# Routing choices spread in another order, masks of one job moved, and two later steps moved, in a fused two-layer kernel

## Chip, cores, metric

One Trainium2 chip, one core. The metric is the device time of one execution in microseconds (us). A difference of 0.3% (1.2 us here) is about what a measurement of this kernel can tell from no change.

## What is computed

Two transformer-like layers on an input of 2 x 1024 x 128 in float32, each of the four blocks followed by a residual and a layer norm. Layer 0 is a time-decay attention (a scan) and an fp8 product. Layer 1 is a long convolution block (done here by transforms and products of spectra) and then the part that this change touches, a mixture of experts over two rounds:

```python
logits = _gelu(xf @ w_r1 + b_r1) @ w_r2 + b_r2
top_p, top_i = jax.lax.top_k(probs, K)            # K = 2 of 8 experts
top_p = top_p / jnp.sum(top_p, axis=-1, keepdims=True)
...
for _ in range(NUM_ITER):                         # 2 rounds
    ctx = jnp.concatenate([integrated, v], axis=-1)
    shared_ctrl = _gelu(ctx @ w_s1 + b_s1) @ w_s2 + b_s2
    x_shared, v_shared = _inl(shared_ctrl, integrated, v, mu)
    ...
    hidden = _gelu(jnp.einsum('tc,tch->th', ctx_e, w1) + b1)
    ctrl = jnp.einsum('th,tho->to', hidden, w2) + b2
    x_r, v_r = _inl(ctrl, x_e, v_e, mu)           # weighted by top_p, summed over K
    ...
    halt = jax.nn.sigmoid(_gelu(x_next @ w_h1 + b_h1) @ w_h2 + b_h2)
    refined = _gelu(x_next @ w_f1 + b_f1) @ w_f2 + b_f2
    integrated = integrated + halt * refined * integration_weight
```

## The kernel before

The sequence is cut into 4 chunks of 512 tokens (2 batches x 256). Tokens lie along the free axis, features on the 128 partitions. The first part (to about 118 us) does layer 0 and the start of the convolution; its order is not touched. The second part works through eight jobs, `JOBS = ((0, 0), (0, 1), (1, 0), (2, 0), (1, 1), (3, 0), (2, 1), (3, 1))`, each a pair of chunk and round, with the rest of the convolution of chunks 1 to 3 laid between them.

Names used below, with the lines of the profile:

- **TensorE** (PE), **ScalarE** (ACT) and **VectorE** (DVE) each run a list written out by hand. The function `order` is the list for TensorE and ScalarE alike: each of the two runs it with its own version of each step. VectorE's list stands at the end of its block. GpSimd (POOL) does only small powers.
- `ring`: four PSUM banks that the steps take in turn, by numbers that `numbers()` counts. A product that takes number n waits until ScalarE has read number n - 4 (the semaphore `kept`).
- `turn(c)`: transposes of the normalised chunk c (L1344; waits for `xall`, L165). `route_hidden(c)`, `logits(c)` (L1357, L1359): the router; ScalarE copies the result to `lg` (L1501). `pick(c)` on VectorE (L1595 to L1611) finds the two best experts (`topb`) and the gap of their logits.
- `spread(c)`: products that repeat each token's choice over the partitions: k = 0 and 1 the first and second choice (L1369), k = 2 the two choices on one half each, the mixed pair's (L1372), and the gap's tanh (L1378). ScalarE makes the tanh `tg` (L1505), copies the three choices (`xtm` L1508, `idxm` L1512), and makes two weights `cpair` (L1517, L1518) from the spread gap.
- `choices(c)` (L1617, `ohT`) and `masks_early`, `masks_late` on VectorE (L1625, `hm`): seven masked copies of the hidden units `h` of a job, one of them for the mixed pair.
- `hidden(j, e)` (L1388, L1390), e = 0 to 4: hidden units of job j, with the GELU on ScalarE (L1525, L1529). `shared` (L1416, L1419) and `pair` (L1399, L1400 biases; L1403, L1408 masked products): the control values alpha, beta, gate. `pair` takes two banks and waits for both before its first product.
- `tail(j, ...)`: `f1a`, `f1b` (L1426, L1428; wait for `xn`, L1715), `h1` (L1431), `f2` (L1434, L1436), `halt` (L1441; ScalarE `hl` L1575). `refine(j)` on VectorE (L1721 and on), then, in a chunk's second round, `turn_back(j)` (L1476) and `finish(j)`, the last norm.
- `forward(c, b)` (L273): the transform of half b of chunk c into the single pair of banks `specbank`. It waits (`prod_done`) until VectorE has read the previous half from there: in `products_now(3, 0)` that read is L355, for earlier chunks it is L391 in `products_late`. ScalarE then copies one half (`odd`, L286).
- `products_now(c, b)` on VectorE: L347 to L377; its argument `between` runs other work in the middle (behind L349), `pause` runs it behind L363.
- `long_stats(3)`, `long_apply(3)`: the norm ahead of `turn(3)`; `post_alpha_slots(4, ...)` (L1692 to L1698) belongs to job 4.

TensorE executes f32 products of 128 x 512 in two passes, so the trace shows two matmuls for each.

Of the kernel before, what the change touches and what calls it, by code (L numbers as in the profile page):

```python
# [45 lines left out]
HU = PAIRS + 1  # L46
# [130 lines left out]
def two_layers(nc, x_tok, x_feat, vecs, bias8, bcast, biases, w_a, w_b, k_time, d_skip, w_c, w64, w32, const, out):  # L177
    ds = bass.ds
    with ExitStack() as keep:
# [886 lines left out]
        with ExitStack() as s2:  # L1066
# [43 lines left out]
            def order(turn, route_hidden, logits, spread, hidden, pair, shared, tail, last_pieces, forward, inverse, project_out, turn_back):  # L1110
# [20 lines left out]
                forward(1, 1)  # L1131
                spread(0)
                beta(0)
# [17 lines left out]
                forward(2, 1)  # L1151
                pair(1, ALPHA)
                spread(1)
                hiddens(2)
# [16 lines left out]
                turn_back(1)  # L1171
                tail(2, "f1a")
# [3 lines left out]
                hiddens(3, 2, HU)  # L1176
# [3 lines left out]
                forward(3, 1)  # L1180
                beta(3)
# [22 lines left out]
                hiddens(5, 2, HU)  # L1204
                tail(4, "f2")
                tail(4, "halt")
                spread(3)
                turn_back(4)

                beta(5)  # L1210
# [24 lines left out]
            def numbers():  # L1235

                table = {}

                def count(*key):
                    table[key] = len(table) + 1  # L1240

                def spread(c):
                    for k in range(4):
                        count("spread", c, k)

                def pair(j, part, half=None):
# [8 lines left out]
                order(lambda c: count("turn", c), lambda c: count("route", c), lambda c: count("logits", c), spread, lambda j, e: count("hid", j, e),  # L1255
                      pair, shared, lambda j, what, half=None: count("tail", j, what, half), skip, skip, skip, skip, skip)
                return table
# [72 lines left out]
            def _(pe):  # L1330
# [30 lines left out]
                def spread(c):  # L1361
                    if c == 0:
                        pe.wait_ge(ident_cast, 1)
                    pe.wait_ge(S["picked"], c + 1)
                    for k in range(3):
                        dst = bank(N["spread", c, k])
                        for q in range(TILES):
                            if k < 2:
                                ins = pe.matmul(dst[:, q * P:(q + 1) * P], topb[c % 2][:, q, k:k + 1].to_broadcast([P, P]), identb[:, :], start=True, stop=True)  # L1369
                                continue  # L1370
                            for lo, seated in ((0, 0), (HID, 1)):
                                ins = pe.matmul(dst[lo:lo + HID, q * P:(q + 1) * P], topb[c % 2][:, q, seated:seated + 1].to_broadcast([P, HID]), identb[:, :],  # L1372
                                                start=True, stop=True)
                        ins.then_inc(S["full"], 1)
                    dst = bank(N["spread", c, 3])
# [104 lines left out]
                order(turn, route_hidden, logits, spread, hidden, pair, shared, tail, last_pieces, forward, inverse, project_out, turn_back)  # L1480

            @block.scalar
            def _(act):
# [19 lines left out]
                def spread(c):  # L1503
                    act.wait_ge(S["gap_ready"], c + 1)
                    act.activation(tg[c % 2][:, :], gap[c % 2][:, :], ACT.Tanh, scale=0.5).then_inc(S["tg_ready"], 1)  # L1505
                    for k in range(2):
                        src = bank(N["spread", c, k])
                        act.activation(idx(c)[:, k, :], src[:, :], ACT.Copy).then_inc(S["kept"], 1)  # L1508
# [3 lines left out]
                    act.activation(idxm[:, c % 2, :], src[:, :], ACT.Copy).then_inc(S["kept"], 1)  # L1512
                    act.wait_ge(scal_set, 1)
# [70 lines left out]
                order(turn, route_hidden, logits, spread, hidden, pair, shared, tail, last_pieces, forward, skip, skip, skip)  # L1584

            @block.vector
            def _(dve):
# [31 lines left out]
                def mask(j, g, picked, k):  # L1619
# [4 lines left out]
                    dve.wait_ge(S["kept"], N["hid", j, g + 1])  # L1624
# [3 lines left out]
                def masks_first(j):  # L1628
                    c = JOBS[j][0]
                    mask(j, 0, idxm[:, c % 2, :], MIXED)  # L1630
                    mask(j, 1, idx(c)[:, 0, :], 0)

                def masks_next(j):
                    c = JOBS[j][0]
                    for g in range(2, PAIRS):
                        mask(j, g, idx(c)[:, 0, :], g - 1)
                    mask(j, 1, idx(c)[:, 1, :], PAIRS)

                def masks_early(j):
                    masks_first(j)  # L1640
                    masks_next(j)
# [275 lines left out]
```

## Time and profile before

| | |
|---|---|
| runs | 414.8, 414.97, 413.73 us; median 414.8 |
| profiled execution | 413.8 us; span in the trace 411.6 us |
| granted TensorE clock | 0.991 of full speed |
| TensorE busy | 385.2 us (94%) |
| VectorE busy | 328.8 us (80%) |
| ScalarE busy | 190.9 us (46%) |
| chain that ended last, by engine | PE 67%, DVE 24%, ACT 3% |

A row of a timeline reads: start in us, length in us, engine, line, operation, output<-inputs, shapes, count, and in brackets the idle time of that engine just before and what ended it. A row of the waits reads: engine, what waited and its line, what it waited for; total us, times, longest.

### The profile page before, as it was taken

How to read it: one execution, taken by the hardware profiler on the slowest of the kernel's cores; microseconds unless marked ns; L12 is line 12 of the kernel's file. 1: busy time of each engine (PE TensorE's matmuls, PEld its weight loads, DVE VectorE, ACT ScalarE, POOL GpSimd, SP SyncE). 2: the span in 40 equal slices, each digit the busy share in tenths (PEclk: the TensorE clock that was granted, in tenths of full speed). 3: DMA queues.
4: the chain of work that ended last, by engine and by line, in shares of the span. 5: the costliest groups of instructions: out<-in, count | busy, mean ns of one | idle time of the engine just before them, and what ended most of it. 6: DMA issues, size and time to landing. Idle time of an engine off the chain costs nothing.

```text
span 411.6 us, 4601 instructions
## 1 busy us (share of the span) xinstructions
PE 385.2 (94%) x1591; PEld 215.4 (52%) x1591; DVE 328.8 (80%) x673; ACT 190.9 (46%) x321; POOL 34.5 (8%) x48
## 2 busy tenths in 40 slices
PE   8785988899999999989999999999999999999994
PEld 3342566677976376444556454347444434443462
DVE  3899999997983997899998898997846871464575
ACT  3344668663226613454344475262257436225432
POOL 1123323221000000000000000000100000000002
PEclk9999899999999999999999999999999999999998
DMA  6500000040000000000000000000000000000001
GB/s 237 192 0 1 2 1 0 2 166 2 0 2 0 0 2 0 0 2 1 2 1 0 2 0 0 27 1 0 2 0 0 26 2 0 0 2 0 0 0 53
DMA packets 5032, 7.45 MB, mean 18 GB/s; under 512 B 1041, under 2 KB 3730, under 8 KB 4882
## 3 DMA queue, kind: packets, MB, share of 16 engines
q1 hardware_dynamic: 4176, 5.26, 3.7%
q10 hardware_dynamic: 834, 1.91, 1.3%
q8 instruction: 13, 0.21, 0.2%
q14 instruction: 9, 0.07, 0.1%
HBM read 6.12 MB, written 1.05 MB: 17 GB/s over the span
## 4 chain that ended last, share of the span: by engine, by line
PE 67%; DVE 24%; ACT 3%; issue 2%; DMA 1%; POOL 1%; SPq 0%; POOLq 0%; DVEq 0%; ACTq 0%
PE ring L1408 22%; PE ring L1390 7%; PE bankA L200 4%; PE ring L1403 4%; DVE e2v L978 3%; PE ring L1388 3%; PE ring L1426 2%; PE bankA L302 2%; PE timebank L298 2%; PE timebank L302 2%; PE bankA L276 2%; PE specbank L276 2%; PE ring L1441 2%; PE ring L1434 2%; PE ring L1428 2%
## 5 line engine op out<-in xcount | busy, mean ns | idle before, releaser
L1408 PE MATMUL ring<-hm,wc 128*128 128x512 f32 (+1 forms) x252 | 108.9, 581 | 1.2 <-DVE hm L1625 1.2
L1408 PEld LDWEIGHTS ring<-hm,wc 128*128 128x128 f32 x252 | 46.1, 190 | 62.5 <-issue 52.9
L1625 DVE SCALAR_TENSOR_TENSOR hm<-xtm,cst,h 128x512 f32<-128x512 bf16 x48 | 33.0, 745 | 0.8 <-ACT h L1529 0.8
L1529 ACT ACTIVATE h<-ring,vec 128x512 f32<-128x512 f32 x32 | 21.7, 693 | 18.4 <-PE ring L1390 18.4
L200 PE MATMUL bankA<-wconv,h2w 128*128 128x256 f32 x128 | 30.0, 380 | 0.0
L1541 ACT ACTIVATE gts<-ring 128x512 f32<-128x512 f32 (+1 forms) x18 | 9.9, 550 | 41.0 <-PE ring L1408 41.0
L200 PEld LDWEIGHTS bankA<-wconv,h2w 128*128 128x128 f32 x128 | 24.0, 191 | 3.3
L1538 ACT ACTIVATE sps<-ring 128x512 f32<-128x512 f32 x16 | 9.6, 597 | 26.6 <-PE ring L1408 26.6
L1403 PE MATMUL ring<-hm,wc 64*128 64x512 f32 (+1 forms) x84 | 20.6, 569 | 0.0
L1388 PE MATMUL ring<-zs,wc 128*128 128x512 f32 x40 | 20.4, 592 | 0.0
L1390 PE MATMUL ring<-zs,wc 128*128 128x512 f32 x40 | 20.4, 592 | 0.0
L1390 PE MATMUL ring<-xtm,wc 128*128 128x512 f32 x40 | 18.7, 606 | 0.0
L1721 DVE SCALAR_TENSOR_TENSOR f2e<-hl,f2e 128x512 f32<-128x512 f32 (+1 forms) x9 | 5.7, 631 | 15.3 <-ACT hl L1575 15.3
L1320 POOL TENSOR_TENSOR rstdC<-veC,neghalf 128x4 f32<-128x4 f32 (+1 forms) x5 | 4.4, 883 | 147.6 <-DVE veC L157 147.6
L1568 ACT ACTIVATE hf<-ring,vec 128x512 f32<-128x512 f32 (+1 forms) x18 | 10.9, 629 | 10.3 <-PE ring L1426 9.7
L1675 DVE TENSOR_TENSOR sps<-sps,dmx 128x1536 f32<-128x1536 f32 x4 | 7.0, 1759 | 10.6 <-ACT sps L1538 10.6
L1541 ACT ACTIVATE al<-ring 128x512 f32<-128x512 f32 x8 | 4.8, 598 | 23.0 <-PE ring L1408 23.0
L1314 POOL TENSOR_TENSOR rstdB<-veB,neghalf 128x4 f32<-128x4 f32 x3 | 3.4, 1131 | 134.0 <-DVE veB L157 134.0
L881 POOL TENSOR_TENSOR rstdA<-veA,neghalf 128x4 f32<-128x4 f32 x8 | 10.0, 1252 | 49.5 <-DVE veA L157 49.5
L978 DVE RECIPROCAL e2v<-e2v 128x512 f32<-128x512 f32 x4 | 13.4, 3353 | 0.1
L1390 PEld LDWEIGHTS ring<-zs,wc 128*128 128x128 f32 x40 | 7.6, 190 | 9.6 <-issue 9.1
L209 ACT ACTIVATE xtm<-bankA 128x512 f32<-128x512 f32 x8 | 4.8, 598 | 16.4 <-PE bankA L200 16.3
(284 smaller groups left out, 803.3 us busy)
## 6 DMA issues: line engine op xcount, KB each, us to landing
wc<-in_w_c SPq DMA_DIRECT2D x1, 1664.0 KB, 6.7
out<-xall SPq DMA_DIRECT2D x8, 128.0 KB, 1.9
cst<-in_const ACTq DMA_DIRECT2D x1, 838.5 KB, 8.2
wc<-in_x_feat SPq DMA_DIRECT2D x1, 768.0 KB, 9.6
wc<-in_k_time ACTq DMA_DIRECT2D x1, 512.0 KB
bconv<-in_bcast SPq DMA_DIRECT2D x1, 512.0 KB, 10.2
w32s<-in_w SPq DMA_DIRECT2D x1, 288.0 KB, 9.7
wc<-in_x_feat ACTq DMA_DIRECT2D x1, 256.0 KB, 4.0
```

The lines of the kernel that those rows point to most:

```text
L200: ins = pe.matmul(at, h2w[:, n, u % 2, u // 2:u // 2 + P], wconv[:, tap, :], start=False, stop=(h == HALVES - 1 and tap == TAPS - 1))
L276: ins = pe.matmul(at, block_of(C_FWD, par, e, ri), xtm[:, c, b * HALVES + par, :], start=(par == 0), stop=(par == 1))
L302: ins = pe.matmul(at, z[:, e, ri if c == 0 else 1 - ri, cols], block_of(C_INV, par, e, ri), start=(e == 0 and ri == 0), stop=(e == 1 and r ...
L978: rec.go(dve.reciprocal(dn[:, :], dn[:, :]))
L1388: pe.matmul(dst[:, :], wc[:, at + more:at + more + P], vs(c), start=True, stop=False)
L1390: ins = pe.matmul(dst[:, :], wc[:, at:at + P], x3T(c) if rnd == 0 else xs(c), start=(rnd == 0), stop=True)
L1403: pe.matmul(dst[:, at], wc[lo:lo + HID, W_E2 + part * P:W_E2 + (part + 1) * P], hm[lo:lo + HID, seat(j, MIXED), at], start=False, stop=False)
L1408: ins = pe.matmul(dst[:, at], wc[:, w:w + P], hm[:, seat(j, made + g - 1), at], start=False, stop=(g == PAIRS - 1))
L1529: act.activation(h[:, e - 1, :], src[:, :], ACT.Gelu, bias=vec[:, V_BE1 + e - 1:V_BE1 + e]).then_inc(S["kept"], 1)
L1541: act.activation(dst[:, slot, at], src[:, at], ACT.Tanh, scale=0.5).then_inc(S["kept"], 1)
L1568: act.activation(hf[:, q, at], src[:, at], ACT.Gelu, bias=vec[:, V_BF1 + q:V_BF1 + q + 1]).then_inc(S["kept"], 1)
L1625: dve.scalar_tensor_tensor(hm[:, seat(j, k), :], picked, cst[:, C_EG + g:C_EG + g + 1], h[:, g, :], ALU.is_equal, ALU.mult).then_inc(S["hm ...
```

## The change

Five edits in the lists.

1. In `spread`, the mixed pair's choice (k = 2) is spread and copied first, then the two others. A mask waits for the one choice that it reads.
2. The gap's parts leave `spread`: `gap_tanh` (ScalarE's tanh) and `spread_gap` (TensorE's transposes, ScalarE's `cpair`) are steps of their own. The tanh now stands earlier in ScalarE's list. `spread_gap(1)` stands behind `hidden(2, 0)`, `spread_gap(2)` behind `forward(3, 1)`.
3. The seven masks of job 1 run together behind L363 of `products_now(2, 0)`; before, two stood behind L349 and five behind L377.
4. `hidden(3, 2)` moves ahead of `tail(2, "f1a")`; `turn_back(4)` moves behind `beta(5)`.
5. `post_alpha_slots(4, (0,))` moves from ahead of `long_apply(3)` to behind it.

```diff
@@ order
                 forward(1, 1)
+                gap_tanh(0)
                 spread(0)
+                spread_gap(0)
                 beta(0)
...
                 forward(2, 1)
+                gap_tanh(1)
                 pair(1, ALPHA)
                 spread(1)
-                hiddens(2)
+                hidden(2, 0)
+                spread_gap(1)
+                hiddens(2, 1)
                 pair(1, GATE)
...
                 turn_back(1)
+                hidden(3, 2)
                 tail(2, "f1a")
                 tail(2, "f1b")
                 logits(2)
                 tail(2, "h1")
-                hiddens(3, 2, HU)
+                hiddens(3, 3, HU)
+                gap_tanh(2)
                 tail(2, "f2")
                 tail(2, "halt")
                 spread(2)
                 forward(3, 1)
+                spread_gap(2)
                 beta(3)
...
                 hiddens(5, 2, HU)
+                gap_tanh(3)
                 tail(4, "f2")
                 tail(4, "halt")
                 spread(3)
+                spread_gap(3)
+                beta(5)
                 turn_back(4)
-
-                beta(5)
                 hiddens(6)
@@ TensorE, spread
-                    for k in range(3):
+                    for k in (2, 0, 1):
...
+                def spread_gap(c):
                     dst = bank(N["spread", c, 3])
@@ VectorE, mask
-                    dve.wait_ge(S["kept"], N["hid", j, g + 1])
+                    dve.wait_ge(S["kept"], max(N["hid", j, g + 1], N["spread", JOBS[j][0], 2 if k == MIXED else int(k > MIXED)]))
@@ VectorE, list
-                products_now(dve, 2, 0, Xb, lambda: masks_first(1), ready=True)
-                masks_next(1)
-                masks_late(1)
+
+                def masks_of_first():
+                    masks_early(1)
+                    masks_late(1)
+
+                products_now(dve, 2, 0, Xb, ready=True, pause=masks_of_first)
                 products_late(dve, 2, 0, Xb)
...
                 start_base(4)
-                post_alpha_slots(4, (0,))
                 long_apply(dve, 3)
-                post_alpha_slots(4, (1, 2))
+                post_alpha_slots(4)
                 post_gate(4)
```

VectorE, `products_now(2, 0)` from L349 on, then the start of `products_late(2, 0)`, before (`hm` rows are job 1's masks):

```order
L349 TENSOR_TENSOR tt<-specbank,spec 128x2x256
L1625 SCALAR_TENSOR_TENSOR hm<-idxm,cst,h 128x512
L1625 SCALAR_TENSOR_TENSOR hm<-xtm,cst,h 128x512
L353 TENSOR_TENSOR tt<-specbank,spec 128x2x256
L362 TENSOR_TENSOR abc<-abc,tt 128x2x256
L363 TENSOR_TENSOR abc<-abc,tt 128x2x256
L374 TENSOR_TENSOR tt<-abc 128x2x256
L375 TENSOR_TENSOR tt<-abc 128x2x256
L376 TENSOR_TENSOR abc<-tt 128x2x256
L377 TENSOR_TENSOR abc<-tt 128x2x256
L1625 SCALAR_TENSOR_TENSOR hm<-xtm,cst,h 128x512 x5
L389 TENSOR_TENSOR abc<-specbank,spec 128x4x256
```

and now:

```order
L349 TENSOR_TENSOR tt<-specbank,spec 128x2x256
L353 TENSOR_TENSOR tt<-specbank,spec 128x2x256
L362 TENSOR_TENSOR abc<-abc,tt 128x2x256
L363 TENSOR_TENSOR abc<-abc,tt 128x2x256
L1644 SCALAR_TENSOR_TENSOR hm<-idxm,cst,h 128x512
L1644 SCALAR_TENSOR_TENSOR hm<-xtm,cst,h 128x512 x6
L374 TENSOR_TENSOR tt<-abc 128x2x256
L375 TENSOR_TENSOR tt<-abc 128x2x256
L376 TENSOR_TENSOR abc<-tt 128x2x256
L377 TENSOR_TENSOR abc<-tt 128x2x256
L389 TENSOR_TENSOR abc<-specbank,spec 128x4x256
```

All seven masks now stand ahead of L374; the same instructions stand between L349 and L389.

TensorE, from `halt` of job 2 to the first product of `beta(3)`, before:

```order
L1441 MATMUL ring<-hh,w32s 128x128 x4
L1369 MATMUL ring<-identb,topb 128x128 x8
L1372 MATMUL ring<-identb,topb 64x128 x8
L1378 MATMUL ring<-cst,tg 128x128 x4
L273 MATMUL specbank<-xtm,cst 128x256 x4
L1419 MATMUL ring<-hsh,ws 128x512 x2
L1399 MATMUL ring<-ohT,biassplit 128x512
```

and now:

```order
L1455 MATMUL ring<-hh,w32s 128x128 x4
L1384 MATMUL ring<-identb,topb 64x128 x8
L1381 MATMUL ring<-identb,topb 128x128 x8
L273 MATMUL specbank<-xtm,cst 128x256 x4
L1392 MATMUL ring<-cst,tg 128x128 x4
L1433 MATMUL ring<-hsh,ws 128x512 x2
L1413 MATMUL ring<-ohT,biassplit 128x512
```

The transform `forward(3, 1)` (L273) now stands ahead of the gap's transposes (L1378, now L1392).

ScalarE at the same place, before:

```order
L1573 ACTIVATE f2e<-ring,iwh 128x512
L1575 ACTIVATE hl<-ring,scal 128x512
L1505 ACTIVATE tg<-gap 128x4
L1508 ACTIVATE xtm<-ring 128x512 x2
L1512 ACTIVATE idxm<-ring 128x512
L1517 ACTIVATE cpair<-ring,scal 128x512
L1518 ACTIVATE cpair<-ring,scal 128x512
L286 ACTIVATE odd<-specbank 128x512
L1561 ACTIVATE gts<-ring,half 128x512
```

and now:

```order
L1520 ACTIVATE tg<-gap 128x4
L1592 ACTIVATE f2e<-ring,iwh 128x512
L1594 ACTIVATE hl<-ring,scal 128x512
L1526 ACTIVATE idxm<-ring 128x512
L1529 ACTIVATE xtm<-ring 128x512 x2
L286 ACTIVATE odd<-specbank 128x512
L1536 ACTIVATE cpair<-ring,scal 128x512
L1537 ACTIVATE cpair<-ring,scal 128x512
L1580 ACTIVATE gts<-ring,half 128x512
```

`tg` stands ahead of `f2e`, and `odd`, which reads what `forward(3, 1)` writes, stands ahead of both `cpair`.

## Rows read from the trace of the kernel before

**Rows 1.** The page, section 1: busy time of each engine

```profile
PE 385.2 (94%) x1591; PEld 215.4 (52%) x1591; DVE 328.8 (80%) x673; ACT 190.9 (46%) x321; POOL 34.5 (8%) x48
```

**Rows 2.** Waits of TensorE from 117 us to the end

```profile
PE ring L1399 <- ACT cpair L1518: 0.8, 1, 0.8
...
PE ring L1344 <- DVE xall L165: 0.4, 1, 0.4
PE ring L1378 <- ACT tg L1505: 0.3, 2, 0.2
```

**Rows 3.** Timeline of TensorE, job 1's beta and the transform behind it

```profile
178.07 4.56 PE L1408 MATMUL ring<-hm,wc 128*128 128x512 f32 x10 [1.16 <-DVE hm L1625]
...
183.05 1.99 PE L273 MATMUL specbank<-xtm,cst 128*128 128x256 f32 x8
```

**Rows 4.** Timeline of VectorE, from refine(0) to products_late(2, 0)

```profile
162.55 0.69 DVE L1721 SCALAR_TENSOR_TENSOR f2e<-hl,f2e 128x512 f32<-128x512 f32 x1 [2.05 <-ACT hl L1575]
...
170.76 0.69 DVE L349 TENSOR_TENSOR tt<-specbank,spec 128x512 f32<-128x512 f32 x1
...
177.27 3.39 DVE L1625 SCALAR_TENSOR_TENSOR hm<-xtm,cst,h 128x512 f32<-128x512 bf16 x5
...
182.32 0.68 DVE L391 TENSOR_TENSOR tt<-specbank,spec 128x512 f32<-128x512 f32 x1
```

**Rows 5.** Timeline of ScalarE, the tanh of chunk 1

```profile
192.10 0.20 ACT L1505 ACTIVATE tg<-gap 128x4 f32<-128x4 f32 x1
```

**Rows 6.** Timeline of TensorE, tail of job 2 to beta(3)

```profile
233.59 1.10 PE L1426 MATMUL ring<-xn,wc 128*128 128x512 f32 x2 [0.54 <-DVE xn L1715]
...
241.48 0.61 PE L1369 MATMUL ring<-identb,topb 128*128 128x128 bf16 x8
...
243.06 1.89 PE L273 MATMUL specbank<-xtm,cst 128*128 128x256 f32 x8
...
245.85 0.38 PE L1400 MATMUL ring<-ohT,biassplit 64*128 64x512 bf16 x1
```

**Rows 7.** Timeline of ScalarE at the same place

```profile
236.16 0.19 ACT L1501 ACTIVATE lg<-ring 128x32 f32<-128x32 f32 x1
...
244.46 0.80 ACT L1518 ACTIVATE cpair<-ring,scal 128x512 f32<-128x512 f32 x1
245.12 0.63 ACT L286 ACTIVATE odd<-specbank 128x512 f32<-128x512 f32 x1
```

**Rows 8.** Timeline of VectorE at the same place

```profile
236.48 0.37 DVE L1595 MAX8 top<-lg 128x8 f32<-128x8 f32 x4 [1.84 <-ACT lg L1501]
...
242.19 0.68 DVE L355 TENSOR_TENSOR tt<-specbank,spec 128x512 f32<-128x512 f32 x1
```

**Rows 9.** Timeline of VectorE, the norm ahead of turn(3) and post_gate(4)

```profile
288.66 0.17 DVE L157 TENSOR_SCALAR veB<-mvB 128x4 f32<-128x4 f32 x1
...
292.19 1.11 DVE L165 TENSOR_SCALAR xall<-xall,mvB,rstdB 128x128 f32<-128x128 f32 x4
...
298.76 0.69 DVE L1705 SCALAR_TENSOR_TENSOR gts<-gts,sps 128x512 f32<-128x512 f32 x1 [1.35 <-ACT gts L1541]
```

**Rows 10.** The page, section 5: GpSimd's power for that norm

```profile
L1314 POOL TENSOR_TENSOR rstdB<-veB,neghalf 128x4 f32<-128x4 f32 x3 | 3.4, 1131 | 134.0 <-DVE veB L157 134.0
```

**Rows 11.** Timeline of TensorE, turn_back(4) and beta(5)

```profile
313.11 0.66 PE L1476 MATMUL timebank<-cst,base 128*128 128x128 f32 x4 [0.64 <-DVE base L1725]
...
314.66 0.38 PE L1400 MATMUL ring<-ohT,biassplit 64*128 64x512 bf16 x1
```

**Rows 12.** Timeline of ScalarE at the same place

```profile
310.92 0.69 ACT L1575 ACTIVATE hl<-ring,scal 128x512 f32<-128x512 f32 x1
...
313.70 0.81 ACT L1518 ACTIVATE cpair<-ring,scal 128x512 f32<-128x512 f32 x1
```

**Rows 13.** Timeline of VectorE, finish(4) and the later wait in job 6

```profile
318.11 0.88 DVE L150 BATCH_NORM_STATS2 statsC<-timebank 128x6 f32<-128x128 f32 x4
...
344.58 1.76 DVE L1675 TENSOR_TENSOR sps<-sps,dmx 128x1536 f32<-128x1536 f32 x1 [4.98 <-ACT sps L1538]
```

More of the change, by code:

```diff
@@ L1108, in two_layers, with order @@
             block = s2.enter_context(nc.Block())
-            def order(turn, route_hidden, logits, spread, hidden, pair, shared, tail, last_pieces, forward, inverse, project_out, turn_back):
+            def order(turn, route_hidden, logits, gap_tanh, spread, spread_gap, hidden, pair, shared, tail, last_pieces, forward, inverse, project_out, turn_back):
                 def hiddens(j, lo=0, hi=HU):
@@ L1242, in spread @@
                 def spread(c):
-                    for k in range(4):
+                    for k in (2, 0, 1):
                         count("spread", c, k)
+                def spread_gap(c):
+                    count("spread", c, 3)
                 def pair(j, part, half=None):
@@ L1254, in numbers @@
                 skip = lambda *key: None
-                order(lambda c: count("turn", c), lambda c: count("route", c), lambda c: count("logits", c), spread, lambda j, e: count("hid", j, e),
+                order(lambda c: count("turn", c), lambda c: count("route", c), lambda c: count("logits", c), skip, spread, spread_gap, lambda j, e: count("hid", j, e),
                       pair, shared, lambda j, what, half=None: count("tail", j, what, half), skip, skip, skip, skip, skip)
@@ L1364, in spread @@
                     pe.wait_ge(S["picked"], c + 1)
-                    for k in range(3):
+                    for k in (2, 0, 1):
                         dst = bank(N["spread", c, k])
@@ L1374, in spread, with spread_gap @@
                         ins.then_inc(S["full"], 1)
+                def spread_gap(c):
                     dst = bank(N["spread", c, 3])
@@ L1479, in _ @@
                 pe.wait_ge(c_in, 4 * 16)
-                order(turn, route_hidden, logits, spread, hidden, pair, shared, tail, last_pieces, forward, inverse, project_out, turn_back)
+                skip = lambda *key: None
+                order(turn, route_hidden, logits, skip, spread, spread_gap, hidden, pair, shared, tail, last_pieces, forward, inverse, project_out, turn_back)
             @block.scalar
@@ L1501, in logits, with gap_tanh, spread @@
                     act.activation(lg[:, :, :].rearrange("p j e -> p (j e)"), src[:, 0:TILES * EXPERTS], ACT.Copy).then_inc(S["kept"], 1)
-                def spread(c):
+                def gap_tanh(c):
                     act.wait_ge(S["gap_ready"], c + 1)
                     act.activation(tg[c % 2][:, :], gap[c % 2][:, :], ACT.Tanh, scale=0.5).then_inc(S["tg_ready"], 1)
-                    for k in range(2):
-                        src = bank(N["spread", c, k])
-                        act.activation(idx(c)[:, k, :], src[:, :], ACT.Copy).then_inc(S["kept"], 1)
+                def spread(c):
                     if c >= 2:
@@ L1512, in spread, with spread_gap @@
                     act.activation(idxm[:, c % 2, :], src[:, :], ACT.Copy).then_inc(S["kept"], 1)
+                    for k in range(2):
+                        src = bank(N["spread", c, k])
+                        act.activation(idx(c)[:, k, :], src[:, :], ACT.Copy).then_inc(S["kept"], 1)
+                def spread_gap(c):
                     act.wait_ge(scal_set, 1)
@@ L1583, in _ @@
                 skip = lambda *key: None
-                order(turn, route_hidden, logits, spread, hidden, pair, shared, tail, last_pieces, forward, skip, skip, skip)
+                order(turn, route_hidden, logits, gap_tanh, spread, spread_gap, hidden, pair, shared, tail, last_pieces, forward, skip, skip, skip)
             @block.vector
```

10 lines of the change are left out of this document (2 added, 8 removed).

## Prediction

> **What bounds the kernel.** I read the busy times first: TensorE is busy 385.2 us of 411.6 [rows 1], the others are well below. So I went to the waits of TensorE behind 117 us, where the change lies, and then through the timelines of TensorE, VectorE and ScalarE side by side, stall by stall. The reader should see that from there on TensorE hardly stands still: a handful of stalls of 0.2 to 1.2 us, 0.8 for the weights in job 0, 0.4 for the norm ahead of `turn(3)`, 0.3 in two halves for the tanh [rows 2], 1.16 for a mask of job 1 [rows 3], 0.54 for `xn` of job 2 [rows 6], 0.64 for `turn_back(4)` [rows 11]. The change moves work around just these. No work is added or taken away, no DMA moves, so the question at each stall is only: when TensorE no longer waits here, what is the next thing it waits for, and when does that come? Twice the answer is VectorE's read of the spectral bank, and it comes no earlier than before.
>
> **Job 0 (edits 1 and 2).** ScalarE copies `idxm` first, so `ohT` and the masks can start about two copies (1.0 us) sooner. TensorE gains nothing: `pair(0, BETA)` waits for a bank that is free only after the second `cpair` (0.8 us [rows 2]), and ahead of it ScalarE still has the same three copies. VectorE's lead of 1 us is gone at `refine(0)`, before which it stands idle 2.05 us for `hl`, which TensorE's `halt` releases [rows 4]. Cost 0; the end of the range is 0.1 either way, far below what can be told.
>
> **Job 1 (edit 3).** Now masks three to seven start at 177.27, behind L377, and TensorE stalls 1.16 us for the first of them [rows 3, 4]. With all seven behind L363 the mixed mask starts about 173.4 (L349 at 170.76 plus four steps of 0.6 to 0.7), the others follow every 0.68 (3.39 / 5 [rows 4]), the last ends at 178.1, and TensorE, which takes 0.86 for each, never waits: `beta(1)` ends 1.2 us sooner. But the next step but one is `forward(2, 1)`, which waits for L391. L391 ends at 183.00 and the transform starts at 183.05 [rows 3, 4], so it is released by VectorE already now. Between L349 and L391 stand the same instructions in another order, and the start of that stretch still hangs on `hl` [rows 4]. So L391 ends when it did, or a little later, since L389 now follows L377 directly and needs its result. The 1.2 us becomes idle time ahead of `forward(2, 1)`. Bounds: 0 (the same sum) to +0.2 (two extra dependent steps at some 0.1 each, an estimate from the 0.6 and 0.7 between neighbours there); a gain is excluded as long as the sum of the instructions is the same. I take **+0.1**.
>
> **Chunk 1 (edit 2).** `tg` stood behind ScalarE's last `al` and came at 192.10 [rows 5]; earlier in the list it costs TensorE nothing. In exchange the gap's transposes now split `hidden(2, 0)` from its fellows, which costs two more changes between kinds of product, about 0.1 each. Bounds -0.2 to +0.2. I take **0**.
>
> **Chunk 2 (edits 2 and 4), the dearest place.** `hidden(3, 2)` fills the 0.54 us stall before `f1a` [rows 6]. It takes 0.9 us (the pair of passes of row L1426 takes 1.10 with its drain, 0.86 to 0.93 from start to start), so `f1a`, `f1b` and `logits(2)` come 0.3 us later, and with them `lg`, for which VectorE already waits 1.84 us idle [rows 7, 8]. `pick(2)` and `products_now(3, 0)` follow 0.3 us later: L355, which releases `forward(3, 1)`, ends at 243.2 in place of 242.87 [rows 8]. TensorE, on the other hand, has one `hidden` less behind `logits`: it reaches `spread(2)` at 240.9 in place of 241.48 and, 0.95 us on, `forward(3, 1)` at 241.85 (from 241.48 to 243.06 [rows 6] less 0.17 for the wait for `tg` [rows 2] and 0.46 for the gap's transposes). Before, the gap's transposes stood in between, and it came at 243.06, just 0.2 us behind L355. Now it waits 1.35 us, until 243.2. The transform takes 1.8 us, to 245.0. Only then can ScalarE copy `odd`, and both `cpair` stand behind it: `odd` from 245.15, `cpair` from 245.75 and 246.4, the second ends at 247.25 (0.63, then 0.67 to the next, 0.80 long [rows 7]). `beta(3)` needs the bank that the second `cpair` frees. TensorE, with the gap's 0.46 behind the transform and `shared` with 1.0 (245.85 - 243.06 - 1.8 [rows 6]), would be there at 246.6; it gets it at 247.3, in place of 245.85 [rows 6]. Cost **+1.45**. Bounds: +0.75 if `cpair` does not hold TensorE up, +1.6 with the changes between kinds of product. From here to 293 us nothing in the list gives it back: TensorE has no stall there into which a delay could sink.
>
> **Turn 3 (edit 5).** `veB` is ready at 288.83, GpSimd takes 1.1 us [rows 10], so `long_apply(3)` could run at 290.0; it runs at 292.19, behind the four instructions of slot 0 [rows 9]. Moved ahead of them it ends at 291.1 to 291.5, before TensorE arrives, and the stall of 0.4 us [rows 2] goes. The slots end up to 0.7 us later; they are hidden by the 1.35 us that VectorE waits for `gts` before L1705 [rows 9]. Without that cover it would cost what is left over. Bounds -0.5 to 0. I take **-0.45**.
>
> **Chunk 3 (edits 2 and 4).** Two waits go, 0.17 for `tg` and 0.64 for `base` [rows 2, 11]. But `beta(5)` needs the second `cpair` too, and ScalarE goes from `hl` (310.92) without a pause to its end at 314.51 [rows 12]. Only the tanh, 0.1 us, leaves that chain, so `beta(5)` starts at 314.5 in place of 314.66 [rows 11]: -0.15. `turn_back(4)`, which lay in that shadow, now lies behind `beta(5)`, where TensorE waits for nothing: its 0.6 us [rows 11] count in full. Cost **+0.45**, bounds 0 and +0.6. VectorE's `finish(4)` began at 318.11 and now waits for the transposes until 321.5. These 3.4 us are hidden by its 4.98 us of idle time before L1675 [rows 13]; without it, every us over that would hold up job 6.
>
> **Sum.** 0.1 + 0 + 1.45 - 0.45 + 0.45 = +1.55 us on the profiled execution's 413.8 us. That execution lies 1.0 us below the median of 414.8; put on the median, the forecast is 416.3 us, 0.37% slower. A difference of 0.3%, 1.2 us, is about what a measurement of this kernel can tell from no change, so the forecast stands just above that edge.
>
> **Rivals.**
> *1. Every closed stall is kept, and it is faster.* TensorE alone is the bound, and what releases it next has time to spare. Price: 1.16 + 0.54 + 0.34 + 0.4 + 0.64 = 3.1 us [rows 2, 3, 6, 11], so 411.7 us. For it: TensorE's 94% [rows 1], and VectorE's lead of 1 us from job 0 on. Against it: L391 and L355 end within 0.05 to 0.2 us of the transforms they release. It decides from the point where L391 ends by 181.8 and L355 by 241.85, 1.2 us sooner than I find. The Trainium skill, "Perfetto Trace Analysis", section Optimization Strategy, says to find the gaps of the engine that is most contended and to make what they wait for start sooner; followed gap by gap, that is this rival. The rows at 183.05 and 243.06 speak against it, since the next wait stands right behind the gap. Chance 0.12.
> *2. `odd` does not hold up `cpair` long enough to matter.* Then chunk 2 costs 0.75, the sum is +0.85, 415.6 us, which can't be told from no change. For it: before, `cpair` ended at 245.26, 0.6 us ahead of need. Against it: the order of ScalarE's list, in which nothing passes a waiting instruction, as `tg` at 192.10 shows. Chance 0.2.
> *3. `finish(4)` comes too late.* If 2 us of its 3.4 us reach `beta(6)` through the masks of job 6: 418.3 us. Against it: the 4.98 us of idle time. Chance 0.06.
> *The forecast*: 0.62, with a range of its own of 415.4 to 417.2.
>
> **Range and chances.** 413.7 to 417.4 leaves out rival 3 and most of rival 1. Slower by over 0.3% is over 416.04: most of the forecast's share and rival 3, 0.54. Within 0.3%: rival 2 and the forecast's lower part, 0.34. Faster: rival 1, 0.12.
>
> **What would show it.** Right: no stall before job 1's masked products, but 1.3 to 1.5 us of idle time of TensorE before `forward(2, 1)`, released by L391; no wait for `xn` of job 2, but 1.2 to 1.5 us before `forward(3, 1)`, released by L355, and a further 0.5 to 0.8 before `beta(3)`, released by `cpair`; no stall at `turn(3)`; in chunk 3 a stall of 1.2 to 1.5 before `beta(5)`, released by `cpair`; VectorE idle some 3.4 us before `finish(4)`. Wrong: `forward(2, 1)` starting before 182.5, or `beta(3)` starting less than 3.5 us behind the end of L355.

## The result and the profile after

The changed kernel takes 414.79 us in the median (414.39 to 415.71), the kernel before 413.92 on the same chips (413.55 to 414.97): a ratio of 1.0021, 95% interval 1.0013 to 1.0029. It is slower by 0.2%, 0.87 us. The forecast was +1.55 us, 0.37%, with 0.54 on slower by over 0.3%; the result lies inside the range and within 0.3%, to which I had given 0.34. The forecast of 416.3 us is 1.5 us above the result, and only 0.7 of that is the sum. The other 0.9 is the base: 414.8 was the median of three executions, of which two lay at the upper of the two values that the last section tells of, against 413.92 here.

TensorE's busy time on the page after, against 385.2 us in [rows 1]:

```profile
PE 386.4 (94%) x1591; PEld 216.7 (53%) x1591; DVE 328.9 (80%) x673; ACT 190.9 (46%) x321; POOL 34.5 (8%) x48
```

The waits of TensorE from 117 us on, after:

```profile
PE ring L1413 <- ACT cpair L1537: 2.1, 3, 0.8
PE specbank L273 <- DVE tt L391: 1.6, 1, 1.6
PE specbank L273 <- DVE tt L355: 1.3, 1, 1.3
PE specbank L1490 <- DVE base L1736: 1.1, 1, 1.1
PE ring L1440 <- ACT hf L1587: 0.3, 1, 0.3
```

The old waits for a mask, for `xn` and for the norm [rows 2, 3, 6] are gone. In their place stand two waits for VectorE's read of the spectral bank, 1.6 and 1.3 us, and `cpair` is waited for three times in place of one (in job 0, chunk 2 and chunk 3). The timeline of TensorE after, at the places that the prediction named:

```profile
176.11 5.42 PE L1422 MATMUL ring<-hm,wc 128*128 128x512 f32 x12
...
183.50 1.99 PE L273 MATMUL specbank<-xtm,cst 128*128 128x256 f32 x8 [1.60 <-DVE tt L391]
...
234.04 1.02 PE L1440 MATMUL ring<-xn,wc 128*128 128x512 f32 x2
...
243.32 1.99 PE L273 MATMUL specbank<-xtm,cst 128*128 128x256 f32 x8 [1.26 <-DVE tt L355]
245.15 0.60 PE L1392 MATMUL ring<-cst,tg 128*128 128x128 f32 x4
245.68 1.13 PE L1433 MATMUL ring<-hsh,ws 64*128 64x512 f32 x4
247.39 0.37 PE L1413 MATMUL ring<-ohT,biassplit 64*128 64x512 bf16 x1 [0.59 <-ACT cpair L1537]
...
294.20 0.60 PE L1356 MATMUL ring<-cst,xall 128*128 128x128 f32 x4
...
315.24 0.37 PE L1413 MATMUL ring<-ohT,biassplit 64*128 64x512 bf16 x1 [0.75 <-ACT cpair L1537]
...
321.68 0.60 PE L1490 MATMUL timebank<-cst,base 128*128 128x128 f32 x4
322.11 1.02 PE L1402 MATMUL ring<-zs,wc 128*128 128x512 f32 x2
```

Job 1's masked products run without a pause, but `forward(2, 1)` waits for L391; `forward(3, 1)` waits for L355 and `beta(3)` for `cpair`; `turn(3)` waits for nothing; `turn_back(4)` stands behind `beta(5)`.

VectorE at the same places, after:

```profile
182.76 0.68 DVE L391 TENSOR_TENSOR tt<-specbank,spec 128x512 f32<-128x512 f32 x1
...
242.58 0.68 DVE L355 TENSOR_TENSOR tt<-specbank,spec 128x512 f32<-128x512 f32 x1
...
322.31 0.89 DVE L150 BATCH_NORM_STATS2 statsC<-timebank 128x6 f32<-128x128 f32 x4 [3.62 <-PE timebank L1490]
```

**Where the time went.** To find it, the same step's first matmul is looked up in two traces (for `turn(2)` and `inverse(3, 0)` the first matmul behind their transposes). Executions differ by up to 1.5 us before these jobs begin (see the last section), so each start is taken from that of `turn(0)`, which is at 120.45 us before and 120.66 after; `beta(3)` is then at 247.39 - 120.66 = 126.73, before [rows 6] at 245.85 - 120.45 = 125.40, so 1.33 us later. The table gives such differences to the kernel before, in us, from all the experiments (kernels with the same order up to a point agree there to some 0.02 us, as after, e3, e4, e5, e8 and e10 do at `forward(2, 1)`, so the last one is a better measure than a median). "Moved" is a step that stands in another place of the order.

| kernel | forward(2, 1) | turn(2) | beta(3) | inverse(3, 0) | pair(4, GATE) | beta(5) | hidden(6) | near the end |
|---|---|---|---|---|---|---|---|---|
| after | +0.24 | +0.10 | +1.34 | +1.16 | +0.52 | +0.37 | +0.82 | +0.82 |
| e1 | +0.12 | +0.12 | +0.12 | +0.13 | +0.13 | +0.13 | +0.13 | +0.13 |
| e2 | 0.00 | 0.00 | +0.01 | +0.02 | -0.62 | -0.61 | -0.61 | -0.61 |
| e3 | +0.25 | +0.11 | +0.17 | +0.20 | -0.43 | -0.58 | -0.14 | -0.13 |
| e4 | +0.25 | +0.11 | +1.35 | +1.17 | +0.54 | +0.54 | +0.54 | +0.55 |
| e5 | +0.26 | +0.12 | +0.08 | +0.12 | -0.51 | -0.67 | -0.22 | -0.21 |
| e6 | moved | +0.25 | +1.49 | +1.31 | +0.68 | +0.52 | +0.97 | +0.97 |
| e7 | moved | +1.57 | +1.63 | +1.64 | +1.64 | +1.64 | +1.64 | +1.64 |
| e8 | +0.25 | +0.11 | +1.35 | +1.17 | +0.53 | +0.39 | +0.83 | +0.84 |
| e9 | +0.27 | -1.03 | +0.21 | +0.03 | -0.61 | -0.76 | -0.31 | -0.31 |
| e10 | +0.25 | +0.11 | +0.08 | +0.12 | -0.52 | -0.52 | -0.52 | -0.51 |
| e11 | +0.27 | -1.03 | -1.00 | -0.96 | -1.60 | -1.59 | -1.59 | -1.59 |
| e12 | +0.15 | -1.15 | -1.12 | -1.08 | -1.72 | -1.72 | -1.72 | -1.72 |

The row of "after" ends at +0.82, and the medians say 0.87. Read from left to right it gives the change term by term: 0.13 from job 0 (below), 0.11 in job 1, -0.14 in chunk 1, **+1.24 in chunk 2**, -0.18 at `inverse(3, 0)`, -0.64 at `turn(3)`, -0.15 at `beta(5)` and +0.45 behind it.

### The profile page after: what moved, and what is told of

Its sections match the earlier page's. It is cut to its first block, busy times and chain, and to the rows that moved or that the text cites. A ratio compares the mean times of both kernels' runs of the same rounds, so it can differ in the third digit from the quotient of the medians.

```text
span 412.6 us, 4602 instructions
## 1 busy us (share of the span) xinstructions
PE 386.4 (94%) x1591; PEld 216.7 (53%) x1591; DVE 328.9 (80%) x673; ACT 190.9 (46%) x321; POOL 34.5 (8%) x48
## 4 chain that ended last, share of the span: by engine, by line
PE 70%; DVE 19%; ACT 5%; issue 2%; DMA 1%; POOL 1%; SPq 0%; POOLq 0%; DVEq 0%; ACTq 0%
PE ring L1422 25%; PE ring L1404 7%; PE ring L1417 4%; DVE e2v L978 3%; PE ring L1402 3%; PE bankA L200 2%; PE specbank L273 2%; PE bankA L302 2%; PE ring L1440 2%; PE timebank L302 2%; PE timebank L298 2%; PE bankA L276 2%; PE specbank L276 2%; PE ring L1448 2%; PE ring L1455 2%
```

## The experiments

**e1: the masks of job 1 alone (edit 3), in the kernel before.**

```diff
-                products_now(dve, 2, 0, Xb, lambda: masks_first(1), ready=True)
-                masks_next(1)
-                masks_late(1)
+                products_now(dve, 2, 0, Xb, ready=True, pause=masks_of_first)
```

> The kernel before with the masks of job 1 moved, and nothing else. Theory of the waiting bank: the stall of 1.2 us ahead of job 1's third masked product goes, and TensorE waits 1.5 us or so for L391 ahead of forward(2, 1), which starts 0.1 us later than in the kernel before; the whole is 0.1 us slower, which can't be told from no change. Theory that a closed stall is kept: forward(2, 1) starts 1.2 us sooner and the whole is 1.2 us (0.3%) faster.

414.03 us, ratio 0.9996 (0.9985 to 1.0006). Its timeline of TensorE:

```profile
177.08 5.42 PE L1408 MATMUL ring<-hm,wc 128*128 128x512 f32 x12
...
184.48 1.99 PE L273 MATMUL specbank<-xtm,cst 128*128 128x256 f32 x8 [1.61 <-DVE tt L391]
```

The stall of 1.16 us [rows 3] is closed, and 1.61 us of idle time stand before the next wait. In the table nothing is won and 0.12 lost: the stall was moved, not removed.

**e2: the norm alone (edit 5), in the kernel before.**

```diff
                 start_base(4)
-                post_alpha_slots(4, (0,))
                 long_apply(dve, 3)
-                post_alpha_slots(4, (1, 2))
+                post_alpha_slots(4)
```

> The kernel before with the slot of job 4 moved behind the norm ahead of turn(3), and nothing else. From the start-to-start distance in the trace of before (the last product of pair(4, ALPHA) to turn(3)) the stall is worth 0.6 us, by the idle time shown there 0.45. So 0.45 to 0.6 us faster (0.1 to 0.15%), with no new wait before post_gate(4) that TensorE notices. If the slots that now come later hold up xn of job 4, the gain is given back at f1a of job 4: 0.

413.3 us, ratio 0.9981 (0.9971 to 0.9991). Its timeline of VectorE:

```profile
290.18 1.11 DVE L165 TENSOR_SCALAR xall<-xall,mvB,rstdB 128x128 f32<-128x128 f32 x4 [0.90 <-POOL rstdB L1314]
...
298.28 0.69 DVE L1705 SCALAR_TENSOR_TENSOR gts<-gts,sps 128x512 f32<-128x512 f32 x1
```

The norm runs 1.9 us sooner than in [rows 9] (`turn(0)` is 0.16 sooner in this trace), and before L1705 VectorE's wait of 1.35 us is gone: the slots have used up that cover. TensorE gains 0.62 us at `turn(3)` and keeps it to the end. This edit alone is worth taking.

**e3: in the changed kernel, the gap's transposes ahead of the transform again.**

```diff
                 spread(2)
-                forward(3, 1)
                 spread_gap(2)
+                forward(3, 1)
                 beta(3)
```

> The changed kernel with the spread gap of chunk 2 ahead of forward(3, 1) again. Theory that cpair behind odd holds up beta(3): forward(3, 1) still starts when L355 lets it, at the same time as in the changed kernel, the gap's transposes lie in that wait, cpair ends near 244.7, and beta(3) starts 1.25 us sooner, at the end of shared: 1.25 us faster than the changed kernel, some 0.4 us (0.1%) faster than the kernel before. If only the gap's own 0.5 us counts, and cpair does not: 0.5 us faster than the changed kernel, 0.35 slower than before. If every closed stall is kept (TensorE alone the bound), the order of the two steps is of no account: as the changed kernel, 0.87 us slower than before.

413.7 us, ratio 0.999 (0.998 to 1.0). Its waits of TensorE: the one for `cpair` before `beta(3)` is gone, and that for L355 is shorter:

```profile
PE specbank L273 <- DVE tt L391: 1.6, 1, 1.6
PE ring L1413 <- ACT cpair L1537: 1.5, 2, 0.8
...
PE specbank L273 <- DVE tt L355: 0.7, 1, 0.7
```

`beta(3)` comes 1.17 us sooner than in the changed kernel: nearly the whole cost of chunk 2 hangs on the place of these four transposes and of the two `cpair`, which stand ahead of `odd` again in ScalarE's list. 0.21 of it go again by `inverse(3, 0)` (see the section on why), so 0.95 is left at the end, where 1.25 was expected.

**e4: in the changed kernel, `turn_back(4)` ahead of `beta(5)` again.**

```diff
                 spread_gap(3)
-                beta(5)
                 turn_back(4)
+                beta(5)
                 hiddens(6)
```

> The changed kernel with turn_back(4) ahead of beta(5) again. Theory that the transposes lay in the shadow of cpair: beta(5) starts 0.1 to 0.2 us later than in the changed kernel, the 0.43 us behind it go, so 0.3 us faster than the changed kernel, 0.5 to 0.6 us slower than the kernel before, and VectorE's idle time of 3.6 us ahead of finish(4) goes. Theory that a closed stall is kept: the wait of 0.7 us for base comes back, so 0.7 us slower than the changed kernel, 1.5 us slower than the kernel before.

414.33 us, ratio 1.0003 (0.9991 to 1.0015). In the trace `beta(5)` comes 0.17 later and everything behind it 0.28 sooner. The stall for `base` is back, 0.80 us long, and it is still the cheaper order: the products of `turn_back(4)` take the first part of a time in which `beta(5)` has to wait for `cpair` anyway.

**e5: e3, and `hidden(3, 2)` behind `logits(2)` again.**

```diff
                 turn_back(1)
-                hidden(3, 2)
                 tail(2, "f1a")
...
-                hiddens(3, 3, HU)
+                hiddens(3, 2, HU)
```

> The changed kernel with the spread gap of chunk 2 ahead of forward(3, 1) again and hidden(3, 2) back behind h1. Theory of the waiting bank: the stall for xn of job 2 is back (0.6 us from start to start), but f1a, logits and with them pick(2) and L355 come 0.25 us sooner, so forward(3, 1) starts 0.1 to 0.2 us sooner than with the gap alone put back: 0.1 to 0.2 us faster than that one, filling the stall was worth less than nothing. Theory that a closed stall is kept: 0.6 us slower than with the gap alone put back.

414.39 us (413.31 to 414.73), ratio 1.0002 (0.9992 to 1.0013); the trace is 0.08 better than e3's at the end. The wait of 0.5 us for `xn` is back. So filling that stall with `hidden(3, 2)`, by itself, costs 0.1 us in place of gaining 0.5: it delays `lg`, and with it L355.

**e6: in the changed kernel, `forward(2, 1)` behind `pair(1, ALPHA)`,** so that TensorE has 6.5 us of work where it waits for L391. **e7: the same move in the kernel before.**

```diff
-                forward(2, 1)
                 gap_tanh(1)
                 pair(1, ALPHA)
+                forward(2, 1)
                 spread(1)
```

> The changed kernel with forward(2, 1) behind pair(1, ALPHA) in the lists of TensorE and ScalarE. Theory of the waiting bank: the wait of 1.6 us for L391 goes, since L391 ends long before TensorE comes to the transform; pair(1, ALPHA) starts 1.6 + 1.9 us sooner, pair(1, GATE) 1.6 us sooner. But the transform now feeds VectorE 1.4 us later, and the masks of job 2 and xn of job 1 come about 1 us later: of the 1.6 us, 0.3 to 1.0 are left at the end, and new waits of TensorE for hm or xn show in jobs 1 and 2. Theory that TensorE alone is the bound: 1.6 us faster than the changed kernel.

> The kernel before with forward(2, 1) behind pair(1, ALPHA), the masks of job 1 where they were. The stall of 1.2 us for the mask stays, only the 0.2 us ahead of forward(2, 1) go, and VectorE gets the transform later: within 0.3 us of the kernel before. Beside e6 it tells what the masks' new place is worth once the bank is no longer waited for: 0.3 to 1.0 us there against nothing here. If it is as fast as e6 against its own base, the masks' place is of no account.

e6: 414.81 us, ratio 1.0021 (1.001 to 1.0032), no better than the changed kernel. e7: 416.34, ratio 1.0051 (1.0037 to 1.0066); at the end of its trace it is 1.64 us behind the kernel before, where at most 0.3 was expected. TensorE's wait for L391 is gone in both. The timelines of TensorE and of VectorE in e6 show what took its place:

```profile
207.60 1.13 PE L1417 MATMUL ring<-hm,wc 64*128 64x512 f32 x4 [0.18 <-DVE hm L1644]
...
223.54 0.63 PE L1356 MATMUL ring<-cst,xall 128*128 128x128 f32 x4 [0.59 <-DVE xall L165]
```

```profile
190.79 0.70 DVE L329 TENSOR_TENSOR specbank<-specbank,odd 128x512 f32<-128x512 f32 x1 [1.34 <-ACT odd L286]
...
218.95 0.69 DVE L411 TENSOR_TENSOR xall<-timebank,xall 128x512 f32<-128x512 f32 x1
```

Before, VectorE went from L1675 to L329 without a pause, because the transform's result was there. Now it waits 1.34 us for the later transform, and from there to `turn(2)` it runs without a pause into the norm on which TensorE then waits. Against the kernel before, TensorE is 1.8 us ahead at `pair(1, GATE)` and 0.25 behind at `turn(2)`. VectorE sets the end of this stretch; what is late for it is late for all. The gain that was expected of e6 did not come. In e7 the same wait of VectorE is longer:

```profile
193.21 0.70 DVE L329 TENSOR_TENSOR specbank<-specbank,odd 128x512 f32<-128x512 f32 x1 [2.24 <-ACT odd L286]
```

There TensorE still stands 1.17 us for job 1's mask, comes to the transform 1.3 us later than in e6, and `turn(2)` is 1.57 late. So the masks' new place, worth nothing in e1, is worth some 1.3 us at `turn(2)` (1.57 against 0.25; what the other edits add ahead of there, 0.13 and -0.14, cancels) once the transform stands behind `pair(1, ALPHA)`. Both orders are slower than the ones they were made from.

**e8: in the changed kernel, ScalarE's `odd` of `forward(3, 1)` behind both `cpair`.**

```diff
                 def forward(c, b):
-                    keep_odd(act, c, b, Xb)
+                    if (c, b) != (3, 1):
+                        keep_odd(act, c, b, Xb)
...
+                    if c == 2:
+                        keep_odd(act, 3, 1, Xb)
```

> The changed kernel with ScalarE's odd of forward(3, 1) behind both cpair of chunk 2; TensorE's order as in the changed kernel. If odd holds up cpair, beta(3) starts 0.5 to 0.6 us sooner (odd takes 0.5 in ScalarE's list) and the whole is 0.5 us faster than the changed kernel. If cpair waits for the gap's transposes, which stand behind forward(3, 1) on TensorE and end at 245.7, it starts only 0.1 to 0.2 us sooner.

415.69 us from four runs, ratio 1.0054 (1.0033 to 1.0076). In its trace `turn(0)` starts at 121.46, 0.80 later than in the changed kernel (the last section tells why); from there on the table has the two kernels equal to 0.02 us at every point. ScalarE's timeline after, and then that of e8:

```profile
245.35 0.60 ACT L286 ACTIVATE odd<-specbank 128x512 f32<-128x512 f32 x1 [2.00 <-PE specbank L273]
245.85 0.78 ACT L1536 ACTIVATE cpair<-ring,scal 128x512 f32<-128x512 f32 x1
246.52 0.77 ACT L1537 ACTIVATE cpair<-ring,scal 128x512 f32<-128x512 f32 x1
```

```profile
246.66 0.78 ACT L1536 ACTIVATE cpair<-ring,scal 128x512 f32<-128x512 f32 x1 [2.49 <-PE ring L1392]
247.34 0.77 ACT L1537 ACTIVATE cpair<-ring,scal 128x512 f32<-128x512 f32 x1
248.00 0.59 ACT L286 ACTIVATE odd<-specbank 128x512 f32<-128x512 f32 x1
```

With `odd` out of the way, ScalarE stands idle for 2.49 us and `cpair` starts when it did (246.66 less 0.80, the difference of the two starts, is 245.86). What it waits for are the transposes L1392, which in TensorE's list stand behind the transform. `odd` ran inside that wait and cost nothing: neither the 0.5 us nor the 0.1 to 0.2 that were expected came back.

**e9 to e12: what the theory says should be done.** If a closed stall is lost because VectorE sets the next wait, the time is won by putting work of TensorE's own in front of that wait, without making the transform later. Two hidden products of job 2 are ready there. e9 is the changed kernel with them moved:

```diff
+                hiddens(2, 0, 2)
                 forward(2, 1)
                 gap_tanh(1)
                 pair(1, ALPHA)
                 spread(1)
-                hidden(2, 0)
+                hidden(2, 2)
                 spread_gap(1)
-                hiddens(2, 1)
+                hiddens(2, 3)
```

e10 is the changed kernel with the moves of e4 and e5 in it, without e9's. e11 is e10 with e9's. e12 adds, for chunk 0 alone, the old order of the choices:

```diff
-                    for k in (2, 0, 1):
+                    for k in ((0, 1, 2) if c == 0 else (2, 0, 1)):
```

> The changed kernel with hidden(2, 0) and hidden(2, 1) moved ahead of forward(2, 1), into the 1.6 us that TensorE waits there for L391; nothing else differs. Theory (a closed stall is lost unless other work is put where the next wait stands; VectorE is the limit at forward(2, 1), but has 1.0 us to spare before L411, where it waits for project_out(2)): forward(2, 1) starts when it did, the rest of job 1 runs some 1.7 us sooner, VectorE starts L411 of chunk 2 up to 1.0 us sooner, and turn(2) and all behind it comes about 1.0 us sooner: 413.8 us in place of 414.8. Rival A (VectorE is the limit all the way from L349 to turn(2)): a new wait at the masks or at turn(2) takes everything, 414.8 us. Rival B (nothing but TensorE limits here): 1.7 us, 413.1.

> The changed kernel with three moves taken back: spread_gap(2) ahead of forward(3, 1), hidden(3, 2) behind logits(2), turn_back(4) ahead of beta(5). The later spots of the gap's tanh, the masks of job 1 and the norm of edit 5 stay. If the terms of chunk 2 and chunk 3 are independent, the two looks before add up: 0.21 us below the kernel before for the first two, and 0.28 more for the third, so about 0.5 below it, 413.4 us. If instead the gain of the third needs the stall that the first two leave in place, it is 0.2 below.

> The same with hidden(2, 0) and hidden(2, 1) ahead of forward(2, 1) as well. If VectorE's chain between turn(2) and forward(3, 1) starts when turn(2)'s norm does, it shifts as a whole and the 1.0 us of the fill add to the 0.5: 1.5 below the kernel before, 412.4 us. If something in chunk 2 starts at a fixed time set by another engine, the wait for xn of job 2 grows and half or more is lost.

> The same, and in chunk 0 alone the choices are spread and copied in the old order (first, second, mixed). Theory: the 0.13 us that the changed kernel loses before pair(0, BETA) come from the mixed pair's narrower products standing ahead of the first copy, so 0.13 us come back there and stay to the end. If the loss is from the masks' or the tanh's new place, nothing changes.

| kernel | median us (lowest to highest) | ratio to before (95%) |
|---|---|---|
| e9 | 414.06 (413.37 to 414.76) | 0.9999 (0.9989 to 1.0009) |
| e10 | 413.33 (413.18 to 414.39) | 0.9987 (0.9978 to 0.9997) |
| e11 | 412.38 (412.2 to 413.2) | 0.9965 (0.9953 to 0.9977) |
| e12 | 412.09 (412.03 to 412.2) | 0.9954 (0.9941 to 0.9966) |

At the end of the traces all four came as the theory had it (-1.13 against the changed kernel for e9, -0.51, -1.59 and another -0.13). e9's timelines of TensorE, then of VectorE; in the last block the same step of VectorE in the changed kernel:

```profile
182.54 1.96 PE L1405 MATMUL ring<-xtm,wc 128*128 128x512 f32 x4
184.34 1.97 PE L273 MATMUL specbank<-xtm,cst 128*128 128x256 f32 x8
...
223.17 0.63 PE L1357 MATMUL ring<-cst,xall 128*128 128x128 f32 x4 [0.17 <-DVE xall L165]
```

```profile
218.57 0.68 DVE L411 TENSOR_TENSOR xall<-timebank,xall 128x512 f32<-128x512 f32 x1
```

```profile
218.82 0.69 DVE L411 TENSOR_TENSOR xall<-timebank,xall 128x512 f32<-128x512 f32 x1 [1.01 <-PE timebank L311]
```

The two products fill the stall (no idle time is left before the transform), the transform starts when it did, and the rest of job 1 runs 1.5 us sooner. The 1.01 us that VectorE had to wait before L411 in the changed kernel are used up, and 0.17 us of a wait for `xall` stand before `turn(2)`: 1.13 us are kept, the rest of the 1.5 is lost to VectorE. In e11 1.08 of them reach the end, added to the 0.51 of e10; e12 gives 0.13 more. By the traces e12 is 1.7 us faster than the kernel before and 2.5 faster than the changed one; its median, of five executions that all lie at the lower of the two values, says 1.8. The waits of TensorE in e12, from 117 us on, have none for the spectral bank's read left:

```profile
PE specbank L1490 <- DVE base L1735: 1.1, 1, 1.1
PE timebank L1490 <- DVE base L1735: 0.8, 1, 0.8
PE ring L1413 <- ACT cpair L1536: 0.8, 1, 0.8
PE ring L1440 <- DVE xn L1725: 0.6, 1, 0.6
PE ring L1440 <- ACT hf L1586: 0.3, 1, 0.3
PE ring L1356 <- DVE xall L165: 0.2, 1, 0.2
```

Those for `xn` and for `base` that the change had closed are back in it: with them open the kernel is faster than with them closed.

## Why the prediction was off, point by point

| term | forecast | in the trace |
|---|---|---|
| job 0 | 0 | +0.13 |
| job 1 | +0.1 | +0.11 |
| chunk 1 | 0 | -0.14 |
| chunk 2 | +1.45 | +1.24 |
| between | 0 | -0.18 |
| turn(3) | -0.45 | -0.64 |
| chunk 3 | +0.45 | +0.30 |
| sum | +1.55 | +0.82 |

**The sign and the place of the loss held; the size did not.** Every wait on the list of what would show it right is there, and both bank reads release what they were said to release. Two sizes lie outside what was said: 1.60 us before `forward(2, 1)` (1.3 to 1.5 forecast) and 0.75 before `beta(5)` (1.2 to 1.5 forecast; from start to start it is 1.31, as `shared` starts at 312.97, 2.27 ahead, and takes 0.96 elsewhere). Yet the sum is nearly twice the truth, and five of the six misses have the same sign.

**The step that failed: stalls were sized by the idle column, and inserted work by the length of its row.** The end of a matmul in a row is later than the start of its successor: in [rows 6] the pair of passes lasts 1.10, and from start to start two passes take 0.86 (the first two pairs of `hiddens(4)` start at 252.27 and 253.13). So idle time in brackets is shorter than the time that really falls out, and the length is longer than what an inserted step costs. Three terms carry that:

- *`turn(3)`*: bracket 0.4, gain 0.64. In the trace before, the first matmul behind `turn(3)` came 0.64 later than unbroken starts would give.
- *`turn_back(4)`*: length 0.66, charged as 0.6, cost 0.43: after, it starts at 321.68 and the next product at 322.11.
- *`hidden(3, 2)`*: I set its 0.86 against a stall of 0.54 and let `logits` come 0.3 later. Counted by starts the stall was 0.78 and `f1b` came 0.08 later. L355 ends at 243.26 - 0.21 = 243.05 on the clock of the trace before, 0.18 later than there; 0.10 of this was brought along from the steps ahead of `turn(2)`. So this step makes it 0.08 later, in place of the 0.33 that led to 243.2, and these 0.25 account for chunk 2's miss of 0.21.

**Chunk 2, the mechanism.** "Only then can ScalarE copy `odd`, and both `cpair` stand behind it" named one of two chains and left the other out: the gap's transposes, which edit 2 put behind the transform in TensorE's list, were counted on TensorE's way to `beta(3)` and not on the way to `cpair`, which reads them. e8 shows that they hold `cpair` without `odd`. In the changed kernel the two chains let go together: `cpair` starts at 245.85, 0.10 behind the end of the transposes (245.75) and 0.50 behind the start of `odd` (245.35), and 0.49 is what `odd` takes from start to start where the next copy waits for nothing. So `odd` alone, with the transposes early, should cost about the same; no run has that order, as e3 moves both. That the number came near with one chain left out is luck. Rival 2 had its premise right, and its price wrong: without `odd`, the cost is not 0.75 but the same 1.24. Its price was also added up wrongly: TensorE "would be there" at 245.0 + 0.46 + 1.0 = 246.46, not at 246.6, so that bound should have been +0.6; the forecast does not use it.

**A stall that I did not see.** "TensorE has no stall there into which a delay could sink" is wrong by 0.18. VectorE's L377 ended at 279.68 in the kernel before and the first transposes of `inverse(3, 0)` started at 279.82, 0.97 behind the start of the two passes ahead of them, where 0.86 is usual; no bracket shows it. After, L377 ends at 280.37 and the transposes start at 281.26, 0.86 behind the passes ahead, so VectorE is far ahead. The transposes themselves then take 3.58 to the next step, in place of 3.65, so 0.11 and 0.07 of the delay sink in. In e1, e3, e5, e7, e10, e11 and e12, where TensorE comes earlier, they start 0.15 behind the end of L377 again.

**Job 0.** Cost 0 was wrong by 0.13. I had only counted that ScalarE has three copies either way. With the mixed choice first, a product of another shape (128*64 in its row, in place of 128*128) stands behind the transform and ahead of the first copy. In the trace before, the wide products start at 131.38 and the first copy at 131.80, 0.42 later; after, the narrow ones start at 131.68 and the first copy at 132.14, 0.46 later. The other 0.09 is that the first spread itself starts later behind the transform (131.68 - 0.21 = 131.47), and `cpair` passes both on. e12, which undoes the order for chunk 0 alone, on TensorE and on ScalarE, starts `pair(0, BETA)` at exactly the time of before: that the order costs the 0.13 is shown, that it is the narrower product's place and not the copies' is read from the rows.

**Chunk 1.** The two waits for `tg` in [rows 2] belong to chunks 2 and 3. In chunk 1 no bracket shows one, but in the trace before the gap's transposes start at 192.44, 0.14 behind the end of `tg` ([rows 5]), and 0.49 behind the start of the products ahead, which take 0.34 in job 0. These 0.15 are gone, and the two extra changes between kinds of product hardly show: the five `hidden` take 4.46 us in two parts, 4.43 in one before. -0.14, inside the bounds.

**Rival 1** (every closed stall is kept, 3.1 us) fell as argued: of its five terms that of `turn(3)` alone was kept; 0.15 won at `beta(5)` are given back behind it. The Trainium skill, "Perfetto Trace Analysis", section Optimization Strategy, whose rule I had set beside it, also says that a kernel whose most contended engine changes over time may gain from interleaving those regimes. e9 agrees with that: in the changed kernel VectorE is busy 15.48 of the 16 us from 176 to 192 us and TensorE 14.40, with its wait of 1.60 in there, and the gain of 1.13 us came from placing TensorE's work of the next job into that wait.

**Rival 3** (`finish(4)` too late) fell too: VectorE waits 3.62 us before it, near the 3.4 expected, and the table shows the same +0.82 from `hidden(6)` to the end.

## What to carry to other kernels

A stall of the busiest engine is worth closing only if its next wait is for something that will then also be earlier; look up what releases the next transfer or bank before counting a gain, and if it is fixed, put other ready work of that engine in front of it (e9) in place of moving the waiting step back (e6). Size a stall, and a step put into a path, from start to start of the instructions around it, not by the idle column or by an instruction's length. A copy whose input stands behind a long step in the producer's list is late however its own list is ordered.

## What the runs showed of the hardware that I had not expected

**The products from 6 us on run at one of two rates.** Nine products of a tile `warm` come first (L859, 0.42 us from start to start in both of these traces). Then, in the profiled execution of the kernel before, and after it in that of e9, TensorE goes on:

```profile
6.01 0.67 PE L749 MATMUL bankA<-wc,wmix 128*128 128x256 f32 x2 [0.81 <-DVE wmix L927]
6.52 0.59 PE L750 MATMUL bankA<-wc,wmix 128*128 128x256 f32 x2
6.95 0.59 PE L749 MATMUL bankA<-wc,wmix 128*128 128x256 f32 x2
```

```profile
6.00 1.19 PE L749 MATMUL bankA<-wc,wmix 128*128 128x256 f32 x2 [0.81 <-DVE wmix L927]
6.99 1.06 PE L750 MATMUL bankA<-wc,wmix 128*128 128x256 f32 x2
7.84 1.06 PE L749 MATMUL bankA<-wc,wmix 128*128 128x256 f32 x2
```

A pair of passes takes 0.43 us from start to start in the one and 0.86 in the other, a factor of two, up to 9.5 us; the granted clock of this stretch reads 1.00 in both. About 1.0 us of it is left at `turn(0)` (121.47 against 120.45) and stays to the end. The same code does both: of the 14 traces, seven have the higher rate by 6.6 us and `turn(0)` at 120.29 to 120.66, and seven keep the lower one past 8.7 us and have `turn(0)` at 121.42 to 121.76. The times of one kernel lie around two values some 1 us apart as well (413.7 and 414.8 for the kernel before), and in the kernels where both values came, the profiled execution's own time is at the value that fits its start. The other executions show no start, so that it makes the two values there too is likely, not shown. It is the reason why differences of a few tenths were read from traces here. What decides between the two starts was not tried.
